# Softmax attention on one core: each step's weighting by V in one block of four 512-column products, with maxima turned and the output bank copied at the head of a step

### What does this kernel compute?

```python
q = (x @ Wq + bq).reshape(B, N, NUM_KV, GROUPS, HEAD_DIM)   # as [b, kv, g, n, d]
k = (x @ Wk + bk).reshape(B, N, NUM_KV, HEAD_DIM)
v = (x @ Wv + bv).reshape(B, N, NUM_KV, HEAD_DIM)
scores = jnp.einsum('bghnd,bhsd->bghns', q, k)
attn = jax.nn.softmax(scores / SCALE, axis=-1)
out = jnp.einsum('bghns,bhsd->bghnd', attn, v)
```

### What was edited?

The weighting of a step is no longer cut in two. It is one block of four products of 512 columns, between the third and the fourth score of the next step. It still waits for all four exponentials of the step that it weighs. The turn of the maxima moves to the head of step 1 of a block, ahead of that step's scores, and ScalarE's copy of the output bank moves from behind the first exponential of that step to before it. One semaphore counts whole weightings where two counted halves.

```diff
@@ -1396,29 +1394,20 @@
                                                 tile_position=(0, 32 * qt))
                     last.then_inc(s["turned"], 1)
 
-                def weigh(step, part):
-
+                def weigh(step):
 
                     n, kt = step // KT, step % KT
                     b, h, kv = place(n)
-                    if part == 0:
-                        if kt == 0 and h == 0:
-                            pe.wait_ge(s["v_in"], b * NKV + (kv + 1))
-                        pe.wait_ge(s["expd"], GROUPS * step + 4)
-                        if kt == 0:
-                            pe.wait_ge(s["o_kept"], n + 2)
-                    cols = slice(0, QU) if kt == 0 else slice(part * QUH, (part + 1) * QUH)
-                    closing = kt == KT - 1 and part == 1 and n + 2 >= BLOCKS
+                    if kt == 0 and h == 0:
+                        pe.wait_ge(s["v_in"], b * NKV + (kv + 1))
+                    pe.wait_ge(s["expd"], GROUPS * step + 4)
+                    if kt == 0:
+                        pe.wait_ge(s["o_kept"], n + 2)
                     for g in range(GROUPS):
-                        last = nc.tensor.matmul(o_ps[32 * g:32 * g + 32, cols], v_now[:, kt, kv, :],
-                                                probs[(GROUPS * step + g) % 16][:, cols],
-                                                start=(kt == 0), stop=closing, tile_position=(0, 32 * g))
-                    last.then_inc(s[f"weighted{part}"], 1)
-
-                def weigh_back(step, back, part):
-
-                    if step >= back:
-                        weigh(step - back, part)
+                        last = nc.tensor.matmul(o_ps[32 * g:32 * g + 32, :], v_now[:, kt, kv, :],
+                                                probs[(GROUPS * step + g) % 16][:, :], start=(kt == 0),
+                                                stop=(kt == KT - 1 and n + 2 >= BLOCKS), tile_position=(0, 32 * g))
+                    last.then_inc(s["weighted"], 1)
 
                 def score(step, g):
                     n, kt = step // KT, step % KT
@@ -1446,19 +1435,15 @@
                         halves = []
                     for half in halves[0:2]:
                         maximum(*half)
+                    if kt == 1 and step // KT + 1 < BLOCKS:
+                        turn_maxima(step // KT + 1)
                     for g in range(GROUPS):
-                        if g == 1:
-                            weigh_back(step, 2, 0 if kt == 2 else 1)
-                            if kt == 1 and step // KT + 1 < BLOCKS:
-                                turn_maxima(step // KT + 1)
-                        if g == 3 and kt != 1:
-                            weigh_back(step, 1, 0)
+                        if g == 3 and step >= 1:
+                            weigh(step - 1)
                         score(step, g)
                         if g in (1, 2) and halves:
                             maximum(*halves[g + 1])
-                weigh(BLOCKS * KT - 2, 1)
-                weigh(BLOCKS * KT - 1, 0)
-                weigh(BLOCKS * KT - 1, 1)
+                weigh(BLOCKS * KT - 1)
 
             @block.scalar
             def _(act):
@@ -1467,7 +1452,7 @@
                     if n < BLOCKS:
                         act.wait_ge(s["turned"], n + 1)
                     if n >= 2:
-                        act.wait_ge(s["weighted1"], (n - 1) * WEIGHED)
+                        act.wait_ge(s["weighted"], (n - 1) * KT)
                         act.wait_ge(s["max_rounded"], n - 1)
                     ge(act, o_out[n % 2], 16 * ((n - 2) // 2))
                     cols = slice(0, P if n < 2 else QU)
@@ -1477,15 +1462,13 @@
                     at = GROUPS * step + g
                     act.wait_ge(s["scored"], at + 1)
                     if g == 0:
-                        past = step - 3
-                        ge(act, s["weighted1"], past - (past + KT - 1) // KT)
-                        ge(act, s["weighted0"], past)
+                        ge(act, s["weighted"], step - 3)
                     nc.scalar.activation(probs[at % 16][:, :], st_ps[bank_of(at)][:, :], ACT.Exp,
                                          scale=0.25 / (QK_SCALE * QK_SCALE)).then_inc(s["expd"], 1)
                 keep(0)
                 for step in range(BLOCKS * KT):
                     for g in range(GROUPS):
-                        if g == 1 and step % KT == 1:
+                        if g == 0 and step % KT == 1:
                             keep(step // KT + 1)
                         exponential(step, g)
                 keep(BLOCKS + 1)
```

More of the change, by code:

```diff
@@ L1242, in softmax_attention @@
     QT = QU // P
-    QUH = QU // 2
     KT = N // P
@@ L1254, in softmax_attention @@
     BATCH_EXPS = 2 * NKV * BLOCK_EXPS
-    WEIGHED = KT - 1
     MAX_IN = 16 * len(SIDES) * QT
@@ L1278, in softmax_attention @@
         s = {n: ph.sem(n) for n in ("cleared", "pads", "v_in", "max_scored", "maxed", "turned", "max_rounded",
-                                    "scored", "expd", "weighted0", "weighted1", "o_kept")}
+                                    "scored", "expd", "weighted", "o_kept")}
         def bank_of(n):
```

### What does the profiler show before the change?

The page is one execution under the profiler, slowest core; times in us unless marked ns, Lnnn a source line. Parts: engine busy times, 40 slices in busy tenths (PEclk is TensorE's granted clock), DMA queues, the critical chain, the costliest instruction groups (busy, mean ns, idle before and its releaser), DMA issues. The chain is left out here.

```text
span 2006.2 us, 42355 instructions
## 1 busy us (share of the span) xinstructions
PE 1647.6 (82%) x15122; PEld 944.0 (47%) x15122; DVE 1451.1 (72%) x2836; ACT 1079.9 (54%) x2184; POOL 415.9 (21%) x533
## 2 busy tenths in 40 slices
PE   2897358989999993767999999999997646989950
PEld 1675248976666662321222222222224446967740
DVE  4775777754444445869999999999963967756657
ACT  1443425543333332533999999999994523534422
POOL 2000206631222222220000000000000115734432
PEclk9998859999999996786999999999998957999985
DMA  5700005541212114331111121121004102434445
GB/s 194 291 0 6 24 9 160 163 124 52 61 58 61 59 53 130 117 99 48 45 56 44 42 61 46 36 61 41 12 18 133 52 25 88 144 99 123 123 148 172
DMA packets 113056, 164.43 MB, mean 82 GB/s; under 512 B 20246, under 2 KB 89756, under 8 KB 110556
## 3 DMA queue, kind: packets, MB, share of 16 engines
q1 hardware_dynamic: 97340, 117.85, 19.7%
q0 software_dynamic: 15520, 43.93, 6.0%
HBM read 89.07 MB, written 72.37 MB: 80 GB/s over the span
## 5 line engine op out<-in xcount | busy, mean ns | idle before, releaser
L1500 DVE TENSOR_REDUCE sa_row_max<-psum 128x1 f32<-128x1024 f32 x512 | 582.5, 1216 | 12.3 <-PE psum L1382 12.3
L1483 ACT ACTIVATE sa_probs<-psum 128x512 f32<-128x512 f32 x1024 | 549.8, 597 | 37.5 <-PE psum L1433 27.9
L1382 PE MATMUL psum<-v_k_max,v_q_stack 48*128 48x512 f16 x1024 | 301.2, 398 | 24.4 <-DVE sa_row_max L1500 16.2
L1413 PE MATMUL psum<-sa_probs,sa_v_now 128*32 128x256 f32 (+1 forms) x3840 | 321.0, 406 | 0.1
L1433 PE MATMUL psum<-v_q_stack,sa_k_main 49*128 49x512 f16 x1024 | 309.9, 385 | 1.7 <-ACT sa_probs L1483 1.2
L1953 PE MATMUL psum<-m0w_all,m0fx_xt_high 128*128 x568 | 192.9, 381 | 0.7 <-DVE m0fx_xt_low L1885 0.7
L1433 PEld LDWEIGHTS psum<-v_q_stack,sa_k_main 49*128 49x128 f16 x1024 | 64.6, 94 | 221.2 <-ACT sa_probs L1483 209.5
L1413 PEld LDWEIGHTS psum<-sa_probs,sa_v_now 128*32 128x32 f32 x3840 | 75.7, 108 | 189.8 <-issue 100.0
L1899 DVE TENSOR_TENSOR m0fx_ht_low<-psum,m0fx_ht_high 128x512 f16<-128x512 f32 x71 | 49.1, 692 | 134.4 <-ACT m0fx_ht_high L1867 134.4
L1844 POOL DMA_INDIRECT y_rows<-m0fx_y_sb,m0fx_x_in x71 | 68.1, 959 | 273.4 <-DVE m0fx_y_sb L1906 273.4
L1861 ACT ACTIVATE m0fx_gate<-psum 128x512 f32<-128x512 f32 x71 | 42.4, 598 | 152.3 <-PE psum L1953 152.3
(11 more groups left out here) (349 smaller groups left out, 3381.7 us busy)
## 6 DMA issues: line engine op xcount, KB each, us to landing
x_rows<-la_blank SPq DMA_DIRECT2D x18, 1032.0 KB, 8.2
v_q_stack<-q_scratch SPq DMA_DIRECT2D x192, 64.0 KB, 2.4
m0fx_x_in<-x_rows SPq DMA_DIRECT2D x71, 129.0 KB, 2.0
m1fx_x_in<-x_rows SPq DMA_DIRECT2D x71, 129.0 KB, 2.1
m0fs_stage<-in_up SPq DMA_DIRECT2D x16, 512.0 KB, 4.1
m0g_got<-y_rows SPq DMA_DIRECT2D x32, 256.0 KB, 3.9
o_scratch<-sa_o_sb POOLq DMA_DIRECT2D x32, 256.0 KB, 2.5
wo_o_in<-o_scratch SPq DMA_DIRECT2D x32, 256.0 KB, 3.5
```

Of the source, the lines that this page charges most:

```text
L1382: nc.tensor.matmul(mx_ps[m % 2][:, half * 512:(half + 1) * 512], q_stack[h][side:side + ROWS, head, qt * P:(qt + 1) * P], k_max[side:side ...
L1413: last = nc.tensor.matmul(o_ps[32 * g:32 * g + 32, cols], v_now[:, kt, kv, :], probs[(GROUPS * step + g) % 16][:, cols], start=(kt == 0), ...
L1483: nc.scalar.activation(probs[at % 16][:, :], st_ps[bank_of(at)][:, :], ACT.Exp, scale=0.25 / (QK_SCALE * QK_SCALE)).then_inc(s["expd"], 1)
L1500: nc.vector.tensor_reduce(row_max[n % 2][:, at % QT, column:column + 1], mx_ps[m % 2][:, :], AX.X, ALU.max).then_inc(s["maxed"], 1)
```

### How long did it take before?

| what | before |
|---|---|
| median of 3 runs (lowest, highest) | 2002.23 us (2000.76, 2005.5) |
| profiled execution: its own time, its span | 2008.13 us, 2006.2 us |
| first and last weighting product (L1413) start at | 939.5 us, 1521.7 us |
| busy in 960 to 1480 us: exponentials (L1483), x907 | 489.2 us, mean 596 ns of one |
| busy in 960 to 1480 us: reductions (L1500), x454 | 516.6 us, mean 1216 ns of one |
| VectorE idle ahead of those reductions | 4.8 us |
| granted TensorE clock in 960 to 1480 us | 1.00 |
| granted clock in 900 to 939 us (maxima alone) | 0.50 |
| two half steps of weighting in a block start | 1.11 us apart (1001.75, 1002.86 us) |

### What did the forecast say?

A closed chain of 2.38 us a step was to bound the kernel: 0.85 us more a block, 25 us over 30 blocks, plus 6 us in the last 16 steps, about 30 us; 2032 us, 8 times in 10 between 2015 and 2048.

### Did it help?

Change in run time: +2.0%.

The changed kernel takes 2044.62 us (median of 8 runs, 2041.64 to 2052.09), the kernel before 2004.38 us (8 runs, 2000.76 to 2007.56). The ratio is 1.0205, with a 95% interval of 1.0189 to 1.0221: about 40 us slower.

A forecast was written before the change was run, and what follows sets the result against it.

The forecast's parts named there:

- the ring: Each step: fourth exponential, next step's third score, weighting, fourth score and its exponential sum to 2.38 us, against 2.29 before.
- less work on TensorE: Weighting: one whole holds TensorE 1.00 us, two halves about 0.57 each; a step's own work falls from 2.22 us.
- a step's own work: TensorE's work in one step, said to fall from 2.22 to some 2.0 us with the whole weighting.
- the weighting has to stand behind the third score and its wait: In each step the weighting follows 0.32 us behind the third score, which may start once its bank is free.
- ScalarE's own rate: ScalarE could start an exponential every 0.49 us, as it does once the maxima are over.
- The step with the turn: Step 1 of a block: the bank's copy, 0.49 us, between fourth exponential and weighting adds about 0.15 us.
- The last 16 steps, without maxima: Steps at the end, without maxima: 1.96 us becomes 2.38 us a step, 6 us more.
- The clock: Slow-side risk: the clock, 1.00 here and 0.50 where maxima run alone, could fall with a less busy TensorE.
- The way to the faster side: Chain closes below VectorE's 2.26 us a step; kernel takes about 1995 us; chance of faster by over 0.2%: 0.09.

### Why was the prediction right, and which term of it was mis-sized?

The prediction said about 30 us slower, 2032 us; the change cost 40, and the kernel takes 2044.62 us. The main cause of the slowdown is a closed ring of TensorE and ScalarE that the whole weighting lengthens. With three score banks, a step's fourth exponential frees the bank for the next step's third score; the weighting stands behind that score and the fourth score behind the weighting; its exponential closes the ring. (A step is one round of four scores, four exponentials and one weighting; a bank is a buffer for one score tile.) In the changed kernel it measures 0.05 + 0.60 + 0.32 + 0.99 + 0.43 = 2.39 us a step, in every ordinary step, where the kernel before needed 2.22. Seven such steps in a block make 7 x 0.17 = 1.2 us, which is the whole growth of a block (18.35 to 19.52 us); 30 blocks make 35 us, and the last two blocks, without maxima, another 5 to 6.

- That less work on TensorE would not show: right. Two half weightings hold it for 2 x 0.57 us, one whole for 0.99, and the kernel is slower all the same. The saving turned into waiting. (The prediction put a step's own work at "some 2.0" us; by its own figures, 2.22 less 0.14, it is 2.08. The forecast does not use it.)
- That the ring, and not VectorE, sets the pace, at 2.38 us a step: right, measured 2.39. With half of the maxima left out, which halves VectorE's work, and still three score banks, the step stayed at 2.39 us (2043.08 us for the kernel). With a fourth score bank in the room so freed it fell to 2.07 (1974.71 us), and with each weighting one step later on top of that to 1.97 (1944.43 us).
- That the weighting has to stand behind the third score and its wait: right. With each weighting moved one step later, so that its data was ready a step earlier, it still started 0.32 us behind that score (1104.85 and 1105.17 us), and the kernel took 2045.46 us, as long as the changed one. The Trainium skill, in "TensorE: Matmul & The Clock Gate", section "The mechanism", says of products that they start and end strictly in program order. By that rule the weighting can't pass a score that waits for its bank, and the trace agrees.
- ScalarE's own rate, taken as 0.49 us from starts after the last maxima: right, and the floor that the kernel with four score banks and the later weighting reached (1.97 us for four). The Trainium skill, in "ScalarE: Activation LUTs", section "What ACT_TABLE_LOAD costs", gives 186 ns + 0.833 ns an element for one with immediate scale and bias, and an overlap of 93 ns, which makes an estimate of 613 ns for 512 columns and 520 ns from start to start. This case's trace has 597 and 490 ns; the measurement decides.
- The step with the turn (TensorE's products that bring the next maxima into the output bank) and the copy (ScalarE's, of that bank): this term was mis-sized. It was put at 0.15 us on top of the ring; it is 0.38 (2.77 against 2.39). In this step the ring goes through the copy. Behind the last maxima the copy starts 0.49 us behind the start of the fourth exponential (1525.68 to 1526.17), the weighting 0.74 behind that (1526.91), and with 0.99 and 0.43 the step takes 2.65 us, 0.26 on top: the weighting starts 0.14 us behind the end of the copy, where a score follows an exponential by 0.05. And the sum left out the turn, for which the copy waits. With the products for the maxima ahead of it, it was over so late that the copy started 0.60 us behind the start of the fourth exponential (1017.58 to 1018.18) and not 0.49; the weighting again started 0.74 us behind the copy. That is the other 0.11. The third score was late in this step too (1018.49 us), but the weighting did not start the usual 0.32 us behind it, it started 0.43 behind, 0.74 behind the copy as elsewhere, so it was the copy that held it. In all it is 0.23 us more in each block than forecast, about 7 us of the 10 by which the change cost more (40 for 30); 0.01 us in each of 256 steps is another 2 to 3.
- The last 16 steps, without maxima, were put at 6 us more: right, the stretch from the last reduction to the last weighting grew from 35.4 to 40.9 us.
- The clock, named as a risk on the slow side, stayed at 1.00 of full speed in both kernels from 960 to 1480 us, though TensorE waited more.
- The way to the faster side, a ring below VectorE's 2.26 us, did not come: the terms read off one whole weighting of the kernel before held to 0.01 us.

The moved turn and copy are not the cause. With the whole weighting alone, and both where they had been, the kernel took 2055.66 us; with them moved it took 2044.62. But moved into the kernel with halves they cost 30 us (2034.1, where 2012 had been expected), since there the copy waited 0.94 us in each block for a half weighting that is issued behind the first score. A reader who tries the two parts one at a time would find +30 and +51 us, and together +40: the parts don't add up, as the copy's place is only good when the last weighting comes before it.

### What carries over to other kernels?

Before a long piece of work goes whole between two short ones on an engine that works in order, add up the ring that runs through it: from the wait just ahead of it, through it, to the instruction that ends that wait a turn later. The engine's saved time is worth nothing when the ring is longer than the present step; as the waits are written here, one turn of the ring brings one small piece more than there are buffers (four exponentials for three banks), so either cut the long piece or find one more buffer. The Trainium skill, in "Perfetto Trace Analysis", section "Matmuls", asks that independent groups rotate through different PSUM banks so that the emptying of one overlaps the next; the runs here put a price on the depth of that rotation: the fourth bank was worth 0.32 us in a step of 2.39.

### What did the runs show that was not expected?

- Moving the turn to the head of a step and the bank's copy ahead of one exponential cost 30 us in one kernel and saved 11 us in another that differs only in how the weighting is cut.
- A whole weighting of four products with 512 columns holds TensorE for 0.99 us and a half one for 0.57, so that by these two rows (an estimate) some 0.15 us of each is fixed and 0.42 us goes with 256 columns.
- Halving VectorE's work in the lead, the 32 reductions ahead of the first weighting, moved the first weighting by only 1.7 us, from 939.3 to 937.6 us: the rest of the lead went to other waits, the longest of TensorE's products, 12.6 us, for a transfer.
- With half of the maxima left out, the granted clock stayed at 0.50 for the first four steps (3.69 us each), where the changed kernel left it after one; with the fourth score bank added it stayed for five, and with the later weighting on top for one. In all of them TensorE had come from a lead at 0.50. What makes the difference is not shown.
